# Query halves, token ranks and turned tiles moved to other row-tile slots in an attention and mixture-of-experts kernel

### What is the reference?

```python
def tok(x, gamma, beta, w, b):                # x: 32 x 375 x 192
    xn = layernorm(x) * gamma + beta
    scores = einsum('bnd,d->bn', xn, w) + b[0]
    _, idx = top_k(scores, int(375 * 0.7))     # 262 rows are kept
    return take_along_axis(x, idx[..., None], axis=1)

def attn(x, ...):                              # H = 12 heads of D = 16
    q, k, v = split(x @ w_qkv + b_qkv)         # q is scaled by D ** -0.5
    a = einsum('bhnd,bhmd->bhnm', q, k)
    a = softmax(einsum('bhnm,hg->bgnm', a, w_l) + b_l, axis=-1)
    a = einsum('bhnm,hg->bgnm', a, w_w) + b_w
    return einsum('bhnm,bhmd->bnhd', a, v) @ w_proj + b_proj

def ffn(x, ...):                               # E = 8 experts, 2 for each token
    top_logits, top_idx = top_k(x @ router_w.T, 2)
    top_w = softmax(top_logits)
    for e in range(8):
        w_e = sum(top_w * (top_idx == e), axis=-1)
        out += (silu(x @ Wg[e].T) * (x @ Wu[e].T)) @ Wd[e].T * w_e[:, None]

h = tok(x); h = h + attn(layernorm(h)); h = h + ffn(layernorm(h))
```

### What was edited?

The projection, the routing, the values and the place counts move one slot later. The turned tile lags its scores by four slots and not three, and the rings of `prob` and `wz` grow by one buffer. Each query half gets two slots, one for the rounding on ScalarE and a later one for the subtraction on VectorE; groups 2 and 3 are now made in slots 3 to 9 of the batch that uses them. The two counts of a rank are spread over six slots, one each. GpSimd makes group 3 of the queries behind `hn_make` and the scatter, and no longer ahead of them.

```diff
-P_RING = 5
-Z_RING = 4
+P_RING = 6
+Z_RING = 5
-LAG_T = 3
+LAG_T = 4
-        PROJ, N2T, ROUTE, POS = 8, 16, 18, 23
-        HN, HNT, QQ, KK, VV = 0, 1, 3, 5, 10
-        AV = (19, 4)
-        VALUES_OUT = (23, 7)
-        STATS, MEANS, DOTS, WIDE, TURN, RANK = 3, 4, 5, 10, 11, (14, 15, 18)
-        FIRST_HALVES = {1: 1, 2: 5, 3: 8}
+        PROJ, N2T, ROUTE, POS = 9, 17, 19, 24
+        HN, HNT, QQ, KK, VV = 0, 1, 3, 5, 11
+        AV = (19, 5)
+        VALUES_OUT = (23, 8)
+        STATS, MEANS, DOTS, WIDE, TURN, RANK = 3, 4, 5, 9, 12, 13
-        HALF_SLOTS = {(0, 0): 11, (0, 1): 12, (1, 0): 15, (1, 1): 16, (2, 0): 25, (2, 1): 26, (3, 0): RT, (3, 1): RT + 7}
-        def halves(b, r, behind, nxt, this, prev):
-            own = [(b, g, j) for (g, j), at in HALF_SLOTS.items() if at + behind == r + RT and this and prev]
-            own += [(b, g, j) for g, at in FIRST_HALVES.items() for j in range(2) if at + behind == r and this and not prev]
-            return own + [(b + 1, g, j) for (g, j), at in HALF_SLOTS.items() if at + behind == r and nxt]
+        HALF_SLOTS = {(0, 0): (7, 9), (0, 1): (9, 11), (1, 0): (19, 20), (1, 1): (20, 21),
+                      (2, 0): (RT + 3, RT + 5), (2, 1): (RT + 3, RT + 7), (3, 0): (RT + 5, RT + 9), (3, 1): (RT + 5, RT + 9)}
+        FIRST_HALVES = {1: (1, 2), 2: (5, 6), 3: (6, 7)}
+        def halves(b, r, step, nxt, this, prev):
+            own = [(b, g, j) for (g, j), at in HALF_SLOTS.items() if at[step] == r + RT and this and prev]
+            own += [(b, g, j) for g, at in FIRST_HALVES.items() for j in range(2) if at[step] == r and this and not prev]
+            return own + [(b + 1, g, j) for (g, j), at in HALF_SLOTS.items() if at[step] == r and nxt]
@@ GpSimd, body
-                if nxt:
-                    q_scaled(b + 1, 3)
                 if nxt2:
                     hn_make(b + 2)
                 if b + AHEAD < B:
                     scatter(b + AHEAD)
+                if nxt:
+                    q_scaled(b + 1, 3)
@@ VectorE: rank is split into count_above and count_equal
-                    if b + AHEAD < B and r in RANK:
-                        rank(b + AHEAD, RANK.index(r), VALUES)
-                    if b + AHEAD < B and r == RANK[-1]:
+                    if b + AHEAD < B and 0 <= r - RANK < 2 * TPP:
+                        (count_above, count_equal)[(r - RANK) % 2](b + AHEAD, (r - RANK) // 2, VALUES)
+                    if b + AHEAD < B and r == RANK + 2 * TPP - 1:
                         find_place(b + AHEAD)
```

More of the change, by code:

```diff
@@ L406, in turned_bank @@
             return bank[TURNED[(b * RT + r) % 2]]
-        HALF_SLOTS = {(0, 0): 11, (0, 1): 12, (1, 0): 15, (1, 1): 16, (2, 0): 25, (2, 1): 26, (3, 0): RT, (3, 1): RT + 7}
-        assert all(HALF_SLOTS[g, j] >= min(RT, GT * (g + 1)) for g in range(NG) for j in range(2))
-        def halves(b, r, behind, nxt, this, prev):
-            own = [(b, g, j) for (g, j), at in HALF_SLOTS.items() if at + behind == r + RT and this and prev]
-            own += [(b, g, j) for g, at in FIRST_HALVES.items() for j in range(2) if at + behind == r and this and not prev]
-            return own + [(b + 1, g, j) for (g, j), at in HALF_SLOTS.items() if at + behind == r and nxt]
+        HALF_SLOTS = {(0, 0): (7, 9), (0, 1): (9, 11), (1, 0): (19, 20), (1, 1): (20, 21),
+                      (2, 0): (RT + 3, RT + 5), (2, 1): (RT + 3, RT + 7), (3, 0): (RT + 5, RT + 9), (3, 1): (RT + 5, RT + 9)}
+        FIRST_HALVES = {1: (1, 2), 2: (5, 6), 3: (6, 7)}
+        assert all(HALF_SLOTS[g, j][0] >= min(RT, GT * (g + 1)) for g in range(NG) for j in range(2))
+        def halves(b, r, step, nxt, this, prev):
+            own = [(b, g, j) for (g, j), at in HALF_SLOTS.items() if at[step] == r + RT and this and prev]
+            own += [(b, g, j) for g, at in FIRST_HALVES.items() for j in range(2) if at[step] == r and this and not prev]
+            return own + [(b + 1, g, j) for (g, j), at in HALF_SLOTS.items() if at[step] == r and nxt]
         def value_steps(b, r, prev, this):
@@ L1241, in row_dots, with count_above @@
                 stat_c.end()
-            def rank(s, t, at):
+            def count_above(s, t, at):
                 if t == 0:
@@ L1249, in rank, with count_equal @@
                 rank_c.sync()
[L1250 to L1253, removed]
+                rank_c.mark(dve.tensor_scalar(junk[:, 0, :], bank[at][0:NP, 0:N], score[:, s % X_RING, t:t + 1], 0.0, ALU.is_gt, ALU.add,
+                                              accum_out=above[:, t:t + 1]))
+            def count_equal(s, t, at):
+                rank_c.mark(dve.scalar_tensor_tensor(out=junk[:, 1, :], in0=bank[at][0:NP, 0:N], scalar=score[:, s % X_RING, t:t + 1],
+                                                     in1=earlier[:, t, :], op0=ALU.is_equal, op1=ALU.mult, accum_out=equal[:, t:t + 1]))
             def find_place(s):
@@ L1445, in choose @@
                 for t in range(TPP):
-                    rank(s, t, (*TURNED, VALUES)[s])
+                    count_above(s, t, (*TURNED, VALUES)[s])
+                    count_equal(s, t, (*TURNED, VALUES)[s])
                 find_place(s)
```

### What did one profiled run look like?

One profiled execution on the slowest core, in us unless ns is written; L12 is line 12 of the kernel. 1 busy time (PEld: TensorE's weight loads), 2 busy tenths in 40 slices (PEclk: granted clock), 3 DMA queues, 4 the chain that ended last, 5 costly groups with the idle time before them and its releaser, 6 DMA issues.

```text
span 2728.8 us, 70483 instructions
## 1 busy us (share of the span) xinstructions
PE 2510.2 (92%) x21633; PEld 2275.8 (83%) x21634; DVE 1566.6 (57%) x5115; ACT 1658.2 (61%) x4906; POOL 1697.2 (62%) x2063
## 2 busy tenths in 40 slices
PE   1799999999999999999999999919999999999998
PEld 1688888888888888888888889818888888888887
DVE  4576777777677777777777775552333333333332
ACT  1677777777787777877777777743333333333333
POOL 5667777777777777777777775434444444444444
PEclk9899999999999999999999999969999999999999
DMA  2111111111111111111111110082222222222222
GB/s 62 34 27 26 30 28 30 32 25 35 26 30 28 31 29 27 34 27 31 27 32 28 24 26 15 19 263 35 38 36 36 36 37 37 35 36 37 37 37 29
DMA packets 124203, 101.73 MB, mean 37 GB/s; under 512 B 48309, under 2 KB 113013, under 8 KB 123826
## 3 DMA queue, kind: packets, MB, share of 16 engines
q0 software_dynamic: 41856, 41.42, 9.2%
q1 hardware_dynamic: 82098, 57.12, 8.6%
HBM read 59.15 MB, written 39.05 MB: 36 GB/s over the span
## 4 chain that ended last, share of the span: by engine, by line
PE 66%; ACT 12%; DVE 9%; issue 6%; POOL 5%; DMA 2%; ACTq 0%; POOLq 0%; SPq 0%; DVEq 0%
PE bank L1146 18%; PE bank L1001 11%; PE bank L1012 10%; PE bank L1162 10%; PE bank L1026 5%; ACT prob L829 4%; PE bank L1036 3%; PE bank L1155 3%; PE bank L979 3%; ACT qh L824 2%; ACT wz L835 2%; DVE parts L1236 2%; POOL n L684 2%; ACT pT L843 2%; DVE qh L1273 2%
## 5 line engine op out<-in xcount | busy, mean ns | idle before, releaser
L1001 PE MATMUL bank<-kT,qh 128*120 128x262 f32 x4320 | 738.5, 301 | 8.0 <-DVE qh L1273 8.0
L1012 PE MATMUL bank<-wz,prob 121*88 121x120 f32 x5184 | 686.4, 268 | 38.4 <-ACT wz L835 33.4
L1012 PEld LDWEIGHTS bank<-wz,prob 121*88 121x88 f32 x5184 | 589.1, 158 | 72.6 <-ACT wz L835 71.4
L1001 PEld LDWEIGHTS bank<-kT,qh 128*120 128x120 f32 x4320 | 573.6, 185 | 42.8 <-issue 42.6
L843 ACT ACTIVATE pT<-bank 88x360 f32<-88x360 f32 (+1 forms) x864 | 400.6, 464 | 322.8 <-PE bank L1012 321.0
L1297 DVE TENSOR_REDUCE nmax<-bank 120x1 f32<-120x262 f32 x864 | 367.3, 425 | 329.0 <-PE bank L1001 320.6
L923 ACT ACTIVATE sg<-bank 128x256 f32<-128x256 f32 x414 | 158.6, 383 | 522.6 <-PE bank L1146 522.6
L1146 PE MATMUL bank<-wgu,x_hi 128*128 x1242 | 465.1, 429 | 1.4 <-DVE x_lo L1519 1.4
L647 POOL TENSOR_TENSOR q_full<-qs,late 128x840 f32<-128x840 f32 (+1 forms) x256 | 401.3, 1589 | 74.6 <-DVE qh L1273 45.6
L829 ACT ACTIVATE prob<-bank,nmax 120x262 f32<-120x262 f32 x864 | 406.4, 470 | 44.4 <-DVE nmax L1297 43.1
L756 POOL DMA_INDIRECT out<-yo,to_row x138 | 220.9, 1601 | 332.6 <-DVE yo L1532 295.3
(11 more groups left out here) (171 smaller groups left out, 3492.4 us busy)
## 6 DMA issues: line engine op xcount, KB each, us to landing
xr<-x SPq DMA_DIRECT2D x32, 281.2 KB
wgu<-WgT SPq DMA_DIRECT2D x8, 768.0 KB, 12.3
wgu<-WuT SPq DMA_DIRECT2D x8, 768.0 KB, 14.5
wd<-WdT SPq DMA_DIRECT2D x1, 4608.0 KB, 29.0
x_in<-xs SPq DMA_DIRECT2D x32, 133.4 KB
x_res<-xs SPq DMA_DIRECT2D x32, 132.0 KB
out<-hres SPq DMA_DIRECT2D x32, 132.0 KB
n_rows<-n SPq DMA_DIRECT2D x32, 132.0 KB
```

The lines of the kernel that those rows point to most:

```text
L1001: ins = pe.matmul(score_bank(r)[0:ROWS, 0:KEEP], qh[:, q, ROWS * r:ROWS * r + ROWS], kT[:, (4 * odd + k) * KEEP:(4 * odd + k + 1) * KEEP], ...
L1012: ins = pe.matmul(turned_bank(b, r)[0:TILE, H * n * t:H * n * (t + 1)].rearrange("p (h q) -> p h q", h=H), prob[0:ROWS + 1, (b * RT + r) % ...
```

### How long did it take before?

| | before |
|---|---|
| time, median of 3 | 2722.06 us |
| profiled execution: its time, its span | 2730.56 us, 2728.8 us |
| PE busy (share of the span) | 2510.2 us (92%) |
| DVE busy | 1566.6 us (57%) |
| ACT busy | 1658.2 us (61%) |
| POOL busy | 1697.2 us (62%) |
| PE busy from 200 to 1700 us | 1428.02 us of 1500 |
| mean of one `q_hi` on ACT, one `q_lo` on DVE | 873 ns, 1070 ns |
| the residual sum on DVE in one batch (3 instructions) | 0.86 us |

### What was predicted before the run?

The prediction took TensorE to set the pace in the attention stage (busy 1428 of 1500 us). From 2722 us it took off 54 for shorter waits and added 64 for a new wait: 2732 us, range 2672 to 2762.

### Did it help?

The kernel now needs 1.5% more time.

The changed kernel took 2763.90 us, the median of four runs (2761.73 to 2766.05); the kernel before took 2724.11 us beside it (the median of four, one more than in the table of the time before). The ratio is 1.0146, with a 95% interval of 1.0134 to 1.0158: 1.5% slower, 39.8 us. The profiled execution took 2765.52 us.

The account below looks back on a forecast made before the run.

Parts of the forecast that it names:

- the sign: Whole kernel: slower, 2732 us against 2722; chance of slower by over 0.3% put at 0.42.
- The saving: TensorE's three waits in the attention stage: about 46 us of 1500 go, 1.75 us a batch, 54 us in 31 batches.
- The order behind the late scores: From slot 7: group 2's subtraction ends near 2.7 us, GpSimd's scores near 10, the residual near 12.3.
- a new wait of about 2.2 us in 29 batches, 64 us: TensorE at the value products: wants the residual near 10 us after slot 7 starts, gets it near 12.3.
- the term for the scores on GpSimd: GpSimd's token scores, behind group 0 (3.25 us) and the copy of K (about 0.5 us): 3.5 us.
- The other side: GpSimd's scores ready within ScalarE's slack, slots 3 to 9 running later: no new wait, 2668 us; chance of faster 0.38.

### Why the direction was right and the size was wrong

The prediction was 2732 us, a sum of 54 us saved and 64 us lost, in a range up to 2762; the kernel took 2763.9. It was right in the sign and, but for one link, in the mechanism, and wrong in the size of the loss. That the total came within 2 us of the range is luck, as shown below.

**The main cause.** ScalarE's copy of the token scores was put into slot 9, while the query groups were moved so that GpSimd finishes these scores only 12.3 us after the start of slot 7 (1032.02 against 1019.73 us). ScalarE stood still for 5.7 us a batch, and through it TensorE, for 3.7 us at the turned tile and 0.5 us at the value products. With the copy moved to slot 12 and its turning to slot 13, and nothing else, the kernel took 2717.2 us in place of 2763.9: the whole loss and 7 us more.

**The saving: right for two waits of three.** I expected the waits for the mixing weights, the turned input and the turned normalised rows to shrink by 46 of 59 us in 1500. (With batches of 53.0 us that is 1.63 us a batch and 50 us in 31 batches, where the prediction has 1.75 and 54; its sum would be 2736 us.) All three are gone from TensorE's list of waits in the changed kernel. That alone shows little, as TensorE stood still for longer at another place. In the kernel with three edits on top of the change (the copy of the scores at slot 12, the next residual rows loaded sooner, group 2 subtracted sooner; 2681.2 us), the first and the third are absent as well; the wait for the turned input is 40.1 us there, against 17.0 before. It is in every kernel that loads the residual rows sooner (35.4 to 40.1 us), and at 3.3 us where the copy alone was moved.

**The order behind the late scores: right, but for one link.** The chain was named as group 2's subtraction at slot 7, group 0 on GpSimd, the copy of K, the scores, ScalarE's copy, the exponentials, the reciprocal, the residual sum, the value products. The trace has these links. (Before the change, by the code, the second half of group 2 was subtracted in slot 0 of its own batch, one slot later than the prediction says; its sum does not use that.) It has one link more: ScalarE's copy of the turned tile also stands behind its copy of the scores, and there TensorE spent 3.7 of its 4.2 us, before it came to the value products, where the forecast put the whole wait. What I missed besides is that GpSimd's own list arrives at the same moment: group 0 began 0.38 us behind the subtraction and 0.02 us behind the last send of slot numbers. Subtracting group 2 sooner alone gave 5.6 us back, and relieving the list alone (the next residual rows loaded sooner) gave nothing back and took 41 us more; both together gave 31.6 us back.

**The step that failed: "a new wait of about 2.2 us in 29 batches, 64 us".** The wait measured 4.2 us (113.2 us in 27 batches). Counted from the start of slot 7, the subtraction ended at 2.5 us (forecast 2.7) and TensorE began to wait at 9.6 us (forecast 10), but the scores were ready at 12.3 us and not at 10. Of these 2.3 us, 1.8 lie in the term for the scores on GpSimd. I took 3.5 us for it from the kernel before, where no subtraction ran on VectorE beside them. After the change three subtractions (1026.14 to 1028.98 us) run beside them, and the scores took 5.3 us (1026.68 to 1032.02). Two small instructions hold all of the difference: the first (`sve`) went from 0.25 to 0.64 us, and the power behind it (`sra`) from 0.89 to 2.33 us in every one of 27 batches, before and after:

```profile
L557 POOL TENSOR_TENSOR sra<-sve,half x27: 892/893/894, 205.9 to 1589.0; 125x3 f32<-125x3 f32 x27
L559 POOL TENSOR_TENSOR sra<-sve,half x27: 2327/2328/2330, 207.2 to 1628.2; 125x3 f32<-125x3 f32 x27
```

The delay goes where the subtractions go. With the residual rows loaded sooner and group 2 subtracted sooner (2732.3 us), the three subtractions (1007.84 to 1010.48 us) meet a later instruction of the scores: the power takes 0.89 us again, and a product that takes 0.19 us in the changed kernel takes 1.67 us (the median of 27 batches) and ends 0.05 us behind the last subtraction. The Trainium skill, page "SBUF — State Buffer", section "SBUF: two separate sides", says that a GpSimd instruction that reads SBUF and a VectorE instruction with two inputs in SBUF share a pair of ports as an exclusive lock, so that the loser waits for the whole instruction; the trace of the changed kernel fits this, in that the power ends at 1029.73 us, 0.75 us behind the last subtraction, close to its usual 0.89 us. The last subtraction began at 1027.96 us, 0.56 us after the power by the trace, and still ended before it, in 1.02 us.

**A term that was left out: the clock.** Behind TensorE's wait its granted clock fell. The windows of the changed kernel (time, busy time and instructions of each engine, then the clock, DMA share and GB/s), and the 15 value products of each batch before and after (busy time and mean ns over 28 batches):

```profile
1030.00:1033.00 3.00, 0.00 (x0) 0.00 (x0) 0.00 (x0) 0.95 (x3) 2.18 (x8) 1.00 0.00 0
1033.00:1037.00 4.00, 3.37 (x22) 3.19 (x23) 3.03 (x10) 3.65 (x12) 2.33 (x2) 0.65 0.15 40
...
L988 PE MATMUL bank<-wq,hnT 128*88 128x192 f32 (+1 forms) x420 | 44.0, 256 | 0.0
L990 PE MATMUL bank<-wq,hnT 128*88 128x192 f32 (+1 forms) x420 | 74.3, 364 | 14.3 <-DVE hres L1328 14.3
```

TensorE did nothing from 1030 to 1033 us, and the clock of the 4 us behind it is 0.65 on average, between the levels of 1.2 and 2.4 GHz; from 1035 to 1037 us it is 0.50, the lower level. The 15 value products fall into it: in this batch they took 2.70 us, against 1.58 us in a batch of the kernel before, and over 28 batches their busy time went from 44.0 to 74.3 us, 1.1 us a batch. I had put no price on that.

**Why the loss is still only 1.5%.** The new wait and the slow clock make 5.3 us a batch, where 2.2 were forecast; with the saving as it was forecast, that would be about 2816 us (2722 - 54 + 28 times 5.3). Two savings that I had not counted brought the total back near the range. The first is small: TensorE's idle time before was 2.5 us a batch, of which the three waits are 2.1, and the other 0.4 went too. The second lies in TensorE's busy time. Two windows of 25 whole batches each, one of the kernel before and one of the kernel with those three edits, hold the same 13128 matmuls at the same clock:

```profile
293.00:1621.00 1328.00, 1263.13 (x13128) 1166.63 (x13126) 976.38 (x3401) 1017.26 (x3150) 993.45 (x1151) 0.99 0.14 29
278.00:1575.00 1297.00, 1238.09 (x13128) 1173.01 (x13126) 960.34 (x3401) 1032.51 (x3151) 1040.50 (x1150) 0.99 0.13 30
```

They took 1263.13 and 1238.09 us, 1.0 us a batch less. In the changed kernel the busy time of a batch is 50.5 us as before, although 1.1 us of it are the slow clock's, so there too about 1 us less is left for the matmuls themselves. With that the account closes: 5.3 us, less 2.1, 0.4 and 1.1, is 1.7, and the batch grew by 1.6 us. Matmul ends are modelled, so the busy time before may hold waits too short to be listed; which they were, no run shows.

**The other side: not taken.** That the scores would be ready within ScalarE's slack, at 2668 us, did not come about. The kernel with the three edits, in which ScalarE does not wait for the scores, took 2681.2 us.

### What carries over to other kernels?

An engine that is about 60% busy can still set the period, as GpSimd did here at 63%, if its list has to go round with others within one batch: follow the chain from one iteration to the same place in the next, and see whether the engine that "bounds" the kernel is in it at all. When a consumer is moved to an earlier slot, look up when its producer will be done under the new order, not only whether its own engine has room. And where two holds end within half a microsecond of each other, taking away one may show nothing, as it did here: take away both before either is called harmless.

### What did the hardware show that I had not expected?

A small instruction can take as long as its neighbour on another engine. GpSimd's power of 3 elements a row took 0.89 us with no subtraction beside it and 2.33 us beside three of VectorE's subtractions. VectorE's product of 48 elements a row took 0.18 us in the changed kernel; with the residual rows loaded sooner it took up to 3.02 us, beside 2.82 us of GpSimd's products for a query group. So a duration taken from a trace is safe to carry over only where the same neighbours run beside it.

A wait of about 4 us on TensorE in each batch was paid for again behind it: in every batch of the changed kernel the clock stood at its lower level for part of the stretch that followed, and the value products took 1.7 times as long.
